# Cross-attention: the maximum products in four equal chunks of 402 keys, and with head size 8 each head in a row group of its own

## The diff under test

The 1601 keys are taken in four chunks of 402 columns, the last one starting at 1199 so that it overlaps the third; each head and query tile has four maximum products and four reductions (32 each for a step, in 32 slots of the ring) instead of three of 512 columns and one of 66 (32 products, 26 reductions and slots). Eight instead of six of them run a step ahead. With head size 8 the stack is laid out anew: head hh of the group has rows 32hh to 32hh+31, of which rows 8 to 31 of the group hold its three products; a maximum product contracts 32 rows instead of 96, `score` contracts 128 instead of 98, and the maximum and the ones are in rows 0 and 1. `stack_batch` then issues 12 transfers into `KS` instead of 3, the same 12 into `QS`, and 16 small ones that clear rows 0 and 1 of `QS`. The key buffer is cleared as a whole at the start. With head size 32 only the chunks and the number ahead change.

```diff
@@ -999,20 +999,24 @@
     products = ((0, 0), (1, 0), (0, 1))
-    MAX_AT = 96
+    MAX_AT = 0 if small else 96
+    ROWS = P if small else 98
     GQ = NG if small else 1
     chunks = cuts(S, BANK)
-    REST = 66
-    max_jobs = [(qt, (hh,), c) for c in range(3) for qt in range(QT) for hh in range(HG)]
-    max_jobs += [(qt, tuple(range(HG)), 3) for qt in range(QT)]
+    MW = -(-S // 4) + -(-S // 4) % 2
+    max_cols = [min(c * MW, S - MW) for c in range(4)]
+    max_jobs = [(qt, hh, c) for c in range(4) for qt in range(QT) for hh in range(HG)]
     NM = len(max_jobs)
-    EARLY, MAX_SLOTS = 6, 10
+    EARLY, MAX_SLOTS = 8, 10
     stacked_before = {0: 0, 8: 1, 16: 2}
@@ -1120,6 +1124,7 @@
         spread = sb("spread", [P, NG, T])
         q_parts = nc.dram_tensor(f"{name}_q_parts", [2, P, 2, T], F32, kind="Internal").ap()
         k_parts = nc.dram_tensor(f"{name}_k_parts", [2, P, 2, S], F32, kind="Internal").ap() if small else None
+        zeros = sb("zeros", [2, T]) if small else None
         psA = ps("psA", [P, SLOTS, BANK])
         psS = ps("psS", [P, SR, HG, T])
@@ -1152,8 +1157,8 @@
         if small:
             n_load = 7 + 2 * HG
-            n_first, n_clear = 7, 8
-            K_DMAS, Q_DMAS = len(products), HG * len(products)
+            n_first, n_clear = 9, 10
+            K_DMAS, Q_DMAS = HG * len(products), HG * len(products) + H
         else:
             n_load = 7
             n_first = n_clear = 1
@@ -1247,12 +1252,14 @@
                     wait_apart(sp, r, written, 32 * (u + 1))
                     if scored_to is not None:
                         wait_apart(sp, r, scored, scored_to)
-                    for i, pair in enumerate(products):
-                        sp.dma_start(KS[32 * i:32 * i + 32, slot, :, :].bitcast(F32),
-                                     k_parts[slot].rearrange("(g p) j n -> j p g n", g=NG)[pair[1]]
-                                     ).then_inc(k_stacked[0][slot], 16)
-                        for hh in range(HG):
-                            first = 32 * i + D * hh
+                    for hh in range(HG):
+                        for g in range(NG):
+                            sp.dma_start(QS[0:2, slot, g, hh, :].bitcast(F32), zeros[:, :]).then_inc(q_stacked[slot], 16)
+                        for i, pair in enumerate(products):
+                            first = 32 * hh + D * (i + 1)
+                            sp.dma_start(KS[first:first + D, slot, :, :].bitcast(F32),
+                                         k_parts[slot].rearrange("(g h d) j n -> h j d g n", g=NG, h=HG)[hh, pair[1]]
+                                         ).then_inc(k_stacked[0][slot], 16)
                             sp.dma_start(QS[first:first + D, slot, :, hh, :].bitcast(F32),
                                          q_parts[slot].rearrange("(g h d) j n -> h j d g n", g=NG, h=HG)[hh, pair[0]]
                                          ).then_inc(q_stacked[slot], 16)
@@ -1574,14 +1581,11 @@
                 def score_maxima(g, slot_k, slot_q, some):
-                    for qt, heads, c in some:
-                        slot = take()
-                        a, n = (chunks[c][0], BANK) if c < 3 else (S - REST, REST)
-                        for j, hh in enumerate(heads):
-                            ins = mm(psA[:, slot, j * n:j * n + n],
-                                     QS[0:MAX_AT, slot_q, g if small else 0, hh, qt * P:qt * P + P],
-                                     KS[0:MAX_AT, slot_k, g if small else hh, a:a + n], start=True, stop=True)
-                        ins.then_inc(full[slot], 1)
+                    for qt, hh, c in some:
+                        slot, a = take(), max_cols[c]
+                        rows = slice(32 * hh, 32 * hh + 32) if small else slice(0, MAX_AT)
+                        mm(psA[:, slot, 0:MW], QS[rows, slot_q, g if small else 0, hh, qt * P:qt * P + P],
+                           KS[rows, slot_k, g if small else hh, a:a + MW], start=True, stop=True).then_inc(full[slot], 1)
                 def maxima_rows(s):
@@ -1604,12 +1608,12 @@
                     out = psS[0:n, (k * KT + kt) % SR, :, :]
                     if small:
                         for h0 in range(0, HG, 2):
-                            ins = mm(out[:, h0:h0 + 2, :], KS[0:MAX_AT + 2, slot_k, k % NG, a:a + n],
-                                     QS[0:MAX_AT + 2, slot_q, k % NG, h0:h0 + 2, :], start=True, stop=True)
+                            ins = mm(out[:, h0:h0 + 2, :], KS[0:ROWS, slot_k, k % NG, a:a + n],
+                                     QS[0:ROWS, slot_q, k % NG, h0:h0 + 2, :], start=True, stop=True)
                     else:
                         for hh in range(HG):
-                            ins = mm(out[:, hh, :], KS[0:MAX_AT + 2, slot_k, hh, a:a + n],
-                                     QS[0:MAX_AT + 2, slot_q, 0, hh, :], start=True, stop=True)
+                            ins = mm(out[:, hh, :], KS[0:ROWS, slot_k, hh, a:a + n],
+                                     QS[0:ROWS, slot_q, 0, hh, :], start=True, stop=True)
                     ins.then_inc(scored, 1)
                 def weigh(at, k, kt):
@@ -1760,7 +1764,9 @@
                 clear = Order(dve, cleared)
                 nc.vector.sem_inc(inverted, 1)
                 if small:
-                    clear.link(nc.vector.memset(KS[MAX_AT:P, :, :, :].bitcast(F32), 1.0))
+                    clear.link(nc.vector.memset(zeros[:, :], 0.0))
+                    clear.link(nc.vector.memset(KS[:, :, :, :].bitcast(F32), 0.0))
+                    clear.link(nc.vector.memset(KS[0:2, :, :, :].bitcast(F32), 1.0))
                     clear.link(nc.vector.memset(QS[:, :, :, :, :].bitcast(F32), 0.0))
                     clear.link(nc.vector.memset(wo[:, :, :], 0.0))
                     clear.link(nc.vector.memset(bias[:, :], 0.0))
@@ -1799,12 +1805,10 @@
                 def take_maxima(some):
-                    for qt, heads, c in some:
+                    for qt, hh, c in some:
                         job = ring.take()
-                        n = BANK if c < 3 else REST
                         dve.wait_ge(full[job[0]], filled(job))
-                        src = psA[:, job[0], 0:len(heads) * n].rearrange("p (h n) -> p h n", n=n)
-                        nc.vector.tensor_reduce(maxima[:, qt, heads[0]:heads[0] + len(heads), c], src, AX.X,
+                        nc.vector.tensor_reduce(maxima[:, qt, hh, c:c + 1], psA[:, job[0], 0:MW], AX.X,
                                                 ALU.max).then_inc(free[job[0]], 1)
                 def part_maxima():
```

## What the kernel has to compute

```python
def _L0_xattn_ref(x, cross_input, ...):            # B, T, C = 16, 256, 128; S = 1601; H = 16, D = 8
    ...
    qc = _heads(x @ Wcq + bcq)
    kc = _heads(cross_input @ Wck + bck)
    vc = _heads(cross_input @ Wcv + bcv)
    attc = jnp.einsum('bhqd,bhkd->bhqk', qc, kc) * scale
    y = y + jnp.einsum('bhqk,bhkd->bhqd', jax.nn.softmax(attc, axis=-1), vc)
    y = y.transpose(0, 2, 1, 3).reshape(x.shape[0], T, C)
    return y @ Wp + bp

def _mha(x, y, wq, wk, wv, ...):                   # the same with D = 32 and layer norms ahead of it
    ...
    a = jax.nn.softmax(jnp.einsum('bhsd,bhtd->bhst', q, k) * D ** (-0.5), axis=-1)
    o = jnp.einsum('bhst,bhtd->bhsd', a, v)
```

## Baseline

| what | value |
|---|---|
| median of 3 runs | 5969.64 us |
| profiled execution, its own time | 5962.49 us |
| its span in the trace | 5960.8 us |
| mean granted TensorE clock | 0.907 |
| PE busy over the span | 4842.1 us (81%) |
| DVE busy over the span | 3887.0 us (65%) |
| ACT busy over the span | 2704.3 us (45%) |
| POOL busy over the span | 1902.5 us (32%) |
| 3500 to 5400 us (`c1`): PE, DVE busy | 1812.35, 1248.49 us of 1900 |
| 900 to 1700 us (`c0`): casts of L1825, two for each step | 66, so 33 steps, 24.2 us each |

### One profiled run, no edit

The page is one execution under the profiler, slowest core; times in us unless marked ns, Lnnn a source line. Parts: engine busy times, 40 slices in busy tenths (PEclk is TensorE's granted clock), DMA queues, the critical chain, the costliest instruction groups (busy, mean ns, idle before and its releaser), DMA issues. The chain is left out here.

```text
span 5960.8 us, 116259 instructions
## 1 busy us (share of the span) xinstructions
PE 4842.1 (81%) x39915; PEld 3034.7 (51%) x39915; DVE 3887.0 (65%) x8213; ACT 2704.3 (45%) x3488; POOL 1902.5 (32%) x1318
## 2 busy tenths in 40 slices
PE   5985999999999955159986499999999999997432
PEld 4653555555555544136664256555555565554212
DVE  5765877787878734656663566666666666663468
ACT  2542555555555522124443155555555555554220
POOL 1220000000000022224551266656666666664000
PEclk9996999999999976569998599999999999998765
DMA  1112221212121101257750244334443444431000
GB/s 59 60 42 65 46 68 39 67 40 66 41 70 36 33 4 39 50 132 166 164 114 4 62 102 103 102 97 104 105 102 97 103 103 103 103 100 32 4 0 14
DMA packets 318123, 423.16 MB, mean 71 GB/s; under 512 B 95110, under 2 KB 196363, under 8 KB 315531
## 3 DMA queue, kind: packets, MB, share of 16 engines
q1 hardware_dynamic: 316298, 409.38, 28.0%
q10 hardware_dynamic: 1280, 6.56, 0.4%
HBM read 160.55 MB, written 97.80 MB: 43 GB/s over the span
## 5 line engine op out<-in xcount | busy, mean ns | idle before, releaser
L1807 DVE TENSOR_REDUCE c_maxima<-c_psA 128x1 f32<-128x512 f32 (+1 forms) x3328 | 2076.8, 665 | 723.4 <-PE c_psA L1581 675.1
L1446 ACT ACTIVATE YT<-c_psS 128x1024 f32<-128x1024 f32 (+1 forms) x1664 | 1634.3, 1021 | 1300.4 <-PE c_psS L1607 641.0
L1581 PE MATMUL c_psA<-c_KS,c_QS 96*128 96x512 f32 (+1 forms) x4096 | 1251.2, 393 | 116.6 <-DVE c_KP L1784 51.3
L1362 POOL TENSOR_TENSOR c_sums<-c_sums,YT 128x1024 f32<-128x1024 f32 x448 | 1063.9, 2375 | 96.1 <-POOL c_sums L1362 76.5
L1581 PEld LDWEIGHTS c_psA<-c_KS,c_QS 96*128 96x128 f32 x4096 | 661.9, 191 | 542.6 <-issue 259.7
L1624 PE MATMUL c_psO<-YT,XO 128*32 128x256 f32 (+1 forms) x9984 | 770.2, 389 | 2.2 <-ACT YT L1446 1.8
L1611 PE MATMUL c_psS<-c_QS,c_KS 98*128 98x256 f32 (+1 forms) x3328 | 506.3, 290 | 13.5 <-issue 11.9
L1607 PE MATMUL c_psS<-c_QS,c_KS 98*128 98x512 f32 (+1 forms) x1664 | 495.6, 410 | 7.9 <-issue 7.6
L1611 PEld LDWEIGHTS c_psS<-c_QS,c_KS 98*128 98x128 f32 (+1 forms) x3328 | 443.6, 186 | 91.0 <-issue 47.2
L1624 PEld LDWEIGHTS c_psO<-YT,XO 128*32 128x32 f32 (+1 forms) x9984 | 234.5, 108 | 352.2 <-issue 241.3
L879 DVE TENSOR_REDUCE a_neg_max<-a_psA 128x2 f32<-128x512 f32 (+1 forms) x448 | 283.6, 686 | 113.7 <-PE a_psA L677 112.7
(11 more groups left out here) (288 smaller groups left out, 6096.0 us busy)
## 6 DMA issues: line engine op xcount, KB each, us to landing
c_KS<-c_KP SPq DMA_DIRECT2D x1536, 64.0 KB, 2.0
c_KS<-c_KP SPq DMA_DIRECT2D x768, 72.1 KB, 2.1
c_KS<-c_k_parts SPq DMA_DIRECT2D x48, 800.5 KB, 11.0
c_k_parts<-c_KP SPq DMA_DIRECT2D x16, 1601.0 KB
a_KS<-a_k_parts SPq DMA_DIRECT2D x48, 512.0 KB
a_QS<-a_q_parts SPq DMA_DIRECT2D x48, 512.0 KB
c_QS<-c_q_parts SPq DMA_DIRECT2D x192, 128.0 KB
c_q_parts<-c_QP SPq DMA_DIRECT2D x80, 256.0 KB
```

Of the source, the lines that this page charges most:

```text
L1362: nc.gpsimd.tensor_tensor(sums[:, :, :], before, E[:, (k * KT + q) % ER, :, :], ALU.add).then_inc(added, 1)
L1446: nc.scalar.activation(E[0:n, (k * KT + kt) % ER, :, :], psS[0:n, (k * KT + kt) % SR, :, :], ACT.Exp, scale=scale).then_inc(exped, 1)
L1581: ins = mm(psA[:, slot, j * n:j * n + n], QS[0:MAX_AT, slot_q, g if small else 0, hh, qt * P:qt * P + P], KS[0:MAX_AT, slot_k, g if small ...
L1807: nc.vector.tensor_reduce(maxima[:, qt, heads[0]:heads[0] + len(heads), c], src, AX.X, ALU.max).then_inc(free[job[0]], 1)
```

## A guess before measuring

TensorE was taken to set the pace in the first cross-attention, nearly level with VectorE after the change. The sum was 5970 - 141 (row groups) + 13 (clearing) + 15 (stacking) - 15 (second attention), about 5842 us, range 5750 to 5925.

## Timing with the edit

Run time went up by 9.5%.

The changed kernel takes 6536.8 us (median of four runs, 6528.81 to 6546.99) against 5969.37 us: a ratio of 1.0951, 95% interval 1.0932 to 1.0970. It is slower by 567 us.

What follows compares the result with a forecast made beforehand.

Steps and rivals of the forecast that it cites:

- stacking by more transfers: First cross-attention: 40 transfers a batch instead of 15 end some 8 us later, about 1 us of wait a batch, 15 us.
- The issue time: Stacking a batch in the first cross-attention: each of the 40 transfers takes 0.34 us to issue.
- The row groups: First cross-attention: maximum products overlap, near 0.15 us each; a step takes 22.0 us instead of 24.2, saving 141 us.
- The chunks: Second attention: loses the weight-bound 66-column products, gains VectorE work it has room for; about 15 us faster.
- The price of a reduction itself: VectorE, first cross-attention: about 1 ns a column plus 0.17 us, so 573 ns for 402 columns.
- The counter-case of 6030 us: First attention: products do not overlap, VectorE's extra microsecond and later stacking remain, some 4 us wait a batch; slower had 0.10.
- The clearing, 13 us: Start of the first cross-attention: clearing the key buffer once more before loading, 12,808 columns at 1 ns, adds 13 us.

## Afterwards

### Why the prediction was wrong

The forecast was 5842 us, faster, and the kernel takes 6536.8 us.

- **The main cause, and the step that failed: stacking by more transfers "some 8 us later, which I expect to cost about 1 us of wait a batch", 15 us in the sum.** I priced the 40 transfers of a batch by their issue time alone and left the rate of the data as it was. It fell. The change replaces three transfers of keys into 32 rows by twelve into 8 rows, and with those the DMA engines are only 0.5 busy at 59 to 81 GB/s, where they were about 1.0 busy at 162 to 184 GB/s; from the first issue to the first product that needs the stack it takes 47.8 us instead of 19.5. The transfers start only when the last key projection is copied out, and the end of the next step already needs them, so TensorE waits 23.2 us in each of 15 batches, 347.5 us. The kernel before with its key transfers split in this way, and nothing else changed, took 6425.46 us in one run: 456 of the 567 us. The changed kernel with 32-row transfers in their place took 6257.12 us, 280 us less.
- **The issue time was not what mattered.** I counted 0.34 us for each of 40 issues; the clearing transfers in fact take about 0.6 us. But with the sixteen of them left out the changed kernel took 6522.19 us in one run, only 15 us less.
- **The row groups: the forecast took 141 us from them, and they gave nothing.** It put the maximum products at 0.15 us each. They do overlap: three of 402 columns in a row take 0.38 us, 0.13 us each, where three over 96 rows take 0.65 us, 0.22 us each. (That they would was luck in part: the forecast read it from key projections that last 429 ns and take 0.2 us apiece, but score products of the kernel before, all over the same 98 rows, also last 409 ns and take 227.1/771 = 0.29 us apiece.) But only five of them stand between the others in each pair of key tiles, and the five take 0.97 us, 0.19 us each; with the chunks alone they take 1.11 us. So 0.14 us is saved there, and the four score products after them take 1.13 us instead of 0.93 us, a term that the forecast did not have. A pair of key tiles takes 3.10 us with row groups and 3.04 us without. Scores over 128 rows instead of 98 are not the reason: with that change alone the kernel took 5969.73 us, no difference. What differs is their weight load: over 98 or 128 rows it begins 0.18 to 0.22 us ahead of its product when products over 96 rows stand before it, and together with its product when products over 32 rows do. The Trainium skill, "TensorE: Matmul & The Clock Gate", section "Part 3: Packing small matmuls — row/col tiling", says that a weight load overlaps with matmuls in flight only where its row group differs. These traces do not bear out the "only": the loads that began early share rows 0 to 95 with the product in flight. Why a product over 32 rows holds the next load back, no run here tells, and that the late load is the whole of the added 0.20 us was read from the timelines and not tested by itself.
- **The chunks: "about 15 us faster" in the second attention, where VectorE has room.** It became 57 us longer. With the chunks alone, in both attentions, the kernel took 6079.16 us, 109 us more. The term left out was the ring of three PSUM slots: 32 uses a step instead of 26, often three at once, and TensorE, which runs in order, waits for a slot. In the second attention its waits for VectorE's reductions and copies and for keys grew by 52 us. That VectorE was idle for a third of the stage did not help, since a wait for a slot is a wait for one particular reduction, and the longest of them stood behind a reciprocal of 1.74 us. In the first attention the chunks cost about 69 us, which the waits explain only in part. The price of a reduction itself was right: 573 ns foretold, 569 ns measured.
- **The counter-case of 6030 us** had the right event, late stacking, at 4 us a batch. It measured 23. It also rested on products that do not overlap, and they do.
- **The clearing, 13 us**, was about right: the added memset took 10.7 us, and the first stacking transfer is issued 16.2 us later (511.74 against 495.52).

The parts nearly add up. The stretch from the first maximum of the first attention to the second attention grew by 462.8 us. Of these the waits for the stack are 347.5 us and the chunks 69.4 us (as with the chunks alone), which leaves 45.9 us. With the split transfers alone 47.1 us came on top of the waits, so the rest goes with the waits and not with the row groups; that the two agree so closely is in part luck, as a single profile is good to about 10 us. The lower clock after a wait fits it: in the wait looked at closely, which ended at 1197.74 us, TensorE's granted clock was 0.50 (1.2 GHz) until 1210 us, 12 us later, and 16 value products took 1.93 us there instead of 1.07. With 32-row transfers, where the waits are 3.9 us, the granted clock still was 0.92 over the first attention, against 0.98 with the chunks alone, and 55 us remain besides waits and chunks; the first and second steps of a batch, where the clock was full, took 25.66 and 28.00 us there against 25.91 and 27.67 us with the chunks alone. So the row groups gained nothing, and the 55 us lie mainly in steps with the lower clock. How much the clock alone costs, no run shows by itself.

### What to carry to other kernels

Price a transfer by its shape before its bytes: count the rows of its slowest dimension on both sides, and look in the profile for the DMA share and rate that such a shape gets, for a layout that suits TensorE may halve the busy share of the DMA engines that fill it, as here from about 1.0 to 0.5. Before a buffer ring gets more and shorter uses, look at who waits for its slots, not at how idle the emptying engine is. Products side by side took 0.13 us each in a run of three, but what they saved was lost at the change to another layout: look at where the next weight load begins. After a wait on a transfer, look also at how long the granted clock stays low.

### What the runs showed that I had not expected

- Transfers into 8 rows are slower than half the busy share explains. With the keys split and nothing else changed they move 57 to 67 GB/s at a share of 0.50 to 0.55, those into 32 rows 162 to 184 GB/s at 0.93 to 1.04. For a share of 1 that is 113 to 124 against 156 to 198 GB/s. A lower share need not be slower in this way: at the end of its first stack the kernel before moves 77 GB/s at a share of 0.41, which is 188 for a share of 1. No run here tells why.
- After a wait the clock stays low while TensorE is busy again, here for 12 us. Windows of the kernel after, in which the wait ends in the first:

```profile
1190.00:1200.00 10.00, 2.26 (x18) 1.39 (x18) 1.17 (x3) 0.00 (x0) 0.00 (x0) 0.50 0.38 62
1200.00:1210.00 10.00, 10.00 (x51) 3.83 (x48) 5.32 (x10) 4.36 (x5) 0.73 (x1) 0.50 0.00 0
1210.00:1220.00 10.00, 10.00 (x82) 5.26 (x78) 7.37 (x15) 5.82 (x6) 0.00 (x0) 0.98 0.01 2
```

- A matmul over 128 rows costs the same as one over 98: 409 ns for 512 columns in both, and 0.93 us for four.
